# Graph attention on one core: tiles regrouped from one head to all four, and half a leaky relu on VectorE

## The diff under test

A unit becomes one chunk with all four heads (48 units), and a tile covers 125 key nodes for the four heads: bank pair 0 holds heads 0 and 1, pair 1 heads 2 and 3. The 96 rows of the next chunk are made one chunk ahead, 5 or 4 a tile, none in the tiles 0, 22 and 23 (tiles are numbered from 0); the ring has three banks. All of chunk 0's 96 rows come ahead of the first tile. The value sums of the four heads lie in the four column groups, so that four transposes a chunk replace the summing of groups. Maxima are turned by TensorE, and VectorE makes the shift. In pair 1 ScalarE does the leaky relu of one bank (head 2); for head 3 VectorE makes `4 * max(s, 0)` and TensorE adds `s` again by a fifth score matmul. The weighing comes behind both masks. Two preparation steps fall to each of the first three chunks of a graph, in tiles 21 to 23.

```diff
-LEAD = 2
+RING = 3
+NEXT_ROWS = (0,) + (5, 4) * 9 + (5, 5, 5) + (0,) * 2
...
             def leaky(t):
                 act.wait_ge(tile_scores, t + 1)
-                act.activation(tile_ps[t % 2][0:ROWS, :, 0:SPAN], tile_ps[t % 2][0:ROWS, :, 0:SPAN], ACT.Prelu,
+                banks = slice(0, 2 - t % 2)
+                act.activation(tile_ps[t % 2][0:ROWS, banks, 0:SPAN], tile_ps[t % 2][0:ROWS, banks, 0:SPAN], ACT.Prelu,
                                scale=1.0 / SLOPE, alpha=SLOPE).then_inc(tile_leaky, 1)
...
+            for chunk in range(ALL_CHUNKS):
+                for t in range(TILES):
+                    quad = chunk * TILES + t
+                    leaky(2 * quad)
+                    leaky(2 * quad + 1)
+                    exps(2 * quad)
+                    exps(2 * quad + 1)
+                    if t == 0 and chunk >= 1:
+                        copy_sums(chunk - 1)
...
+            def tile_positive(quad):
+                dve.wait_ge(tile_scores, 2 * quad + 2)
+                dve.tensor_scalar(tile_ps[1][0:ROWS, 1, 0:SPAN], tile_ps[1][0:ROWS, 1, 0:SPAN],
+                                  0.0, 1.0 / SLOPE - 1.0, ALU.max, ALU.mult).then_inc(tile_relu, 1)
...
+            for chunk in range(ALL_CHUNKS):
+                for t in range(TILES):
+                    rows = rows_in(chunk, t)
+                    for i in rows[0:1]:
+                        row_masked_max(chunk + 1, i)
+                    tile_positive(chunk * TILES + t)
+                    for i in rows[1:]:
+                        row_masked_max(chunk + 1, i)
+                        if i == SLOTS - 1:
+                            row_maxima(chunk + 1)
...
             def ring_free(n):
-                if n >= 2:
-                    pe.wait_ge(row_emptied, n - 1)
+                if n >= RING:
+                    pe.wait_ge(row_emptied, n - RING + 1)
...
+            def tile_mask(chunk, t, half):
+                n = 2 * (chunk * TILES + t) + half
+                if t == 0 and half == 0:
+                    pe.wait_ge(shift_loaded[chunk % 2], (chunk // 2 + 1) * 16)
+                pe.wait_ge(tile_leaky, n + 1)
+                if half == 1:
+                    pe.wait_ge(tile_relu, n // 2 + 1)
+                    pe.matmul(tile_ps[1][:, 1, 0:SPAN], k_sb[:, chunk // CHUNKS % 2, 3, t * ROWS:t * ROWS + WIDE],
+                              q_sb[:, chunk % 2, 3, 0:SPAN], start=False, stop=True, skip_group_check=True)
+                for r in range(BLOCKS):
+                    for e in range(2):
+                        last = pe.matmul(tile_ps[half][:, e, r * ROWS:(r + 1) * ROWS],
+                                         pen[:, chunk % 2, r, t * ROWS:t * ROWS + WIDE],
+                                         diag[:, chunk % 2, r, 2 * half + e, :], start=False, stop=True,
+                                         skip_group_check=True)
+                last.then_inc(tile_masked, 1)
...
+                for r in range(BLOCKS):
+                    last = pe.transpose(row_ps[n % RING][0:ROWS, r * 128:(r + 1) * 128],
+                                        sums[:, r * ROWS:(r + 1) * ROWS], ident[:, :])
...
-                    tile_score(u, 2 * d)
-                    for r, g in slots[0:1]:
-                        row_score(w, r, g)
-                    tile_score(u, 2 * d + 1)
-                    for r, g in slots[1:2]:
-                        row_score(w, r, g)
-                    tile_mask(u, 2 * d)
-                    if d > 0:
-                        weigh(u, d - 1)
-                    elif u > 0:
-                        weigh(u - 1, QUADS - 1)
-                    tile_mask(u, 2 * d + 1)
-                    for r, g in slots[2:4]:
-                        row_score(w, r, g)
+                    tile_score(chunk, t, 0)
+                    for i in rows[0:1]:
+                        row_score(chunk + 1, i)
+                    tile_score(chunk, t, 1)
+                    for i in rows[1:3]:
+                        row_score(chunk + 1, i)
+                    tile_mask(chunk, t, 0)
+                    for i in rows[3:]:
+                        row_score(chunk + 1, i)
+                    tile_mask(chunk, t, 1)
+                    if t > 0:
+                        weigh(chunk, t - 1)
+                    elif chunk > 0:
+                        weigh(chunk - 1, TILES - 1)
```

More of the change, by code:

```diff
@@ L143, in gat_kernel, with steps_in, rows_in, row_of @@
         block = ctx.enter_context(nc.Block())
-        SHIFT_STEPS = 6
+        SHIFT_STEPS = 5
         POOL_STEPS = 5 + BLOCKS
+        ROW_START = [sum(NEXT_ROWS[:t]) for t in range(TILES + 1)]
+        def steps_in(chunk):
+            b, c = divmod(chunk, CHUNKS)
+            return [(b + 1, 2 * c), (b + 1, 2 * c + 1)] if b + 1 < B and 2 * c < STEPS else []
+        def rows_in(chunk, t):
+            return range(ROW_START[t], ROW_START[t + 1]) if chunk + 1 < ALL_CHUNKS else range(0)
+        def row_of(chunk, i):
+            if chunk == 0:
+                return i // CHUNKS % BLOCKS, i // (BLOCKS * CHUNKS), i % CHUNKS
+            return i // (HEADS * CHUNKS), i // CHUNKS % HEADS, i % CHUNKS
+        def ring_order():
+            yield "X", 0, 0
+            for s in range(STEPS):
+                if s + 1 < STEPS:
+                    yield "X", 0, s + 1
+                yield "Q", 0, s
+                yield "V", 0, s
+            for i in range(SLOTS):
+                yield "row", 0, i
+            yield "max", 0, 0
+            for chunk in range(ALL_CHUNKS):
+                for t in range(TILES):
+                    for i in rows_in(chunk, t):
+                        yield "row", chunk + 1, i
+                    if t == 1 and chunk >= 1:
+                        yield "final", chunk - 1, 0
+                    if t == TILES - 2 and chunk + 1 < ALL_CHUNKS:
+                        yield "max", chunk + 1, 0
+                    if t >= TILES - 3:
+                        for b, s in steps_in(chunk):
+                            yield "XQV"[t - (TILES - 3)], b, s
+            yield "final", ALL_CHUNKS - 1, 0
+        SLOT = {key: n for n, key in enumerate(ring_order())}
         def alone(engine, semaphore, value):
@@ L150, in alone @@
             engine.sem_inc(passed, 1)
[L155 to L179, removed]
         @block.sync
@@ L198, in store_parts, with parts_all_stored @@
                                  parts[:, k % 2, t, :]).then_inc(parts_stored[k % 2], 16)
[L200 to L211, removed]
+            def parts_all_stored(b):
+                for a in range(2):
+                    sp.wait_ge(parts_stored[a], (b + 1) * (STEPS // 2) * 48)
             def load_adj(i):
@@ L222, in load_q @@
                 if chunk >= 2:
-                    sp.wait_ge(tile_scores, (chunk - 1) * HEADS * PAIRS)
+                    sp.wait_ge(tile_masked, (chunk - 1) * TILES * 2)
                 for lo, rows in ((0, 48), (48, 48), (96, 32)):
@@ L272, in _, with move_shift @@
-            for i in range(2):
-                load_adj(i)
+            def move_shift(chunk):
+                a = chunk % 2
+                sp.wait_ge(shift_step, (chunk + 1) * SHIFT_STEPS)
+                sp.dma_start(shift_dram[a, :, :].rearrange("k (g p) -> g k p", p=ROWS), shift_parts[:, a, :, :]
+                             ).then_inc(shift_stored, 16)
+                sp.wait_ge(shift_stored, (chunk + 1) * 16)
+                if chunk >= 2:
+                    sp.wait_ge(tile_masked, (chunk - 1) * TILES * 2)
+                sp.dma_start(diag[ROWS:128, a, :, :, :].rearrange("k r h p -> k (r h p)"), shift_dram[a, :, :]
+                             ).then_inc(shift_loaded[a], 16)
@@ L283, in _ @@
                 load_adj(i)
-            for chunk in range(2):
-                load_x(chunk)
-            move_shift(0)
+            for r in range(BLOCKS):
+                sp.dma_start(bias_rows[:, r, :],
+                             bias.rearrange("a b h o -> (a b) (h o)").broadcast_to([ROWS, HEADS * OUT])
+                             ).then_inc(bias_loaded, 16)
+            load_x(0)
             for i in range(4, 6):
                 load_adj(i)
-            for u in range(UNITS):
-                chunk, h = divmod(u, HEADS)
+            move_shift(0)
@@ L291, in _ @@
+            for chunk in range(ALL_CHUNKS):
                 b, c = divmod(chunk, CHUNKS)
-                if u + 1 < UNITS:
-                    move_shift(u + 1)
-                if h == 0 and chunk + 1 < ALL_CHUNKS:
+                if chunk + 1 < ALL_CHUNKS:
                     load_q(chunk + 1)
[L296 to L306, removed]
-                    parts_all_stored(b + 1)
-                if c == 3 and b + 1 < B:
-                    load_k(b + 1, h)
-                if h == 2 and chunk >= 1:
-                    store_out(chunk - 1)
-                    if chunk + 1 < ALL_CHUNKS:
-                        load_x(chunk + 1)
+                    load_adj((chunk + 1) * BLOCKS + 2)
@@ new lines, in _ @@
```

(212 more changed lines are left out.)

265 lines of the change are left out of this document (86 added, 179 removed).

## What the kernel has to compute

```python
feats = jnp.einsum('bnf,hfo->bhno', h, kernel)
f_self = jnp.einsum('bnf,hfd->hbnd', h, attention_kernel)
f_other = jnp.einsum('bnf,hfd->hbdn', h, attention_kernel_2)
scores = jnp.einsum('hbnd,hbdm->hbnm', f_self, f_other)
masked = a_h * scores
masked = jnp.where(masked >= 0, masked, 0.2 * masked) / jnp.sqrt(jnp.float32(ATT))
masked = masked + jnp.where(a_h == 0, jnp.float32(-1000000000.0), jnp.float32(0.0))
attn = jax.nn.softmax(masked, axis=-1) * jnp.where(a_h == 0, 0.0, 1.0)
node_features = relu(attn @ feats + bias)
x = layernorm(x + node_features)
```

## Baseline

| what | engine | count | busy us | mean ns of one |
|---|---|---|---|---|
| all | PE | 39072 | 4902.1 (92%) | |
| all | ACT | 4801 | 4402.1 (82%) | |
| all | DVE | 10132 | 3130.2 (58%) | |
| tile scores L632 | PE | 4608 | 1347.2 | 374 |
| mask and shift L646 | PE | 18432 | 1448.5 | 220 |
| rows L620 | PE | 4608 | 1556.5 | 378 |
| weighing L661 | PE | 9216 | 1205.1 | 595 |
| column groups L672 | PE | 1536 | 187.7 | 265 |
| leaky relu L436, 1000 columns | ACT | 2304 | 2190.6 | 987 |
| exponential L444, 1000 columns | ACT | 2304 | 2317.4 | 1006 |
| sums copied L452 | ACT | 192 | 111.7 | 582 |
| masked maximum L504 | DVE | 4608 | 2902.6 | 676 |

### Its profile

How to read it: one execution, slowest core, us unless ns; L and a number is a source line. 1 busy time by engine, 2 the same in 40 slices (tenths; PEclk the granted TensorE clock), 3 DMA queues, 4 the chain that set the end, 5 groups by cost and what they waited for, 6 DMA issues and landing times.

```text
span 5355.3 us, 101350 instructions
## 1 busy us (share of the span) xinstructions
PE 4902.1 (92%) x39072; PEld 2275.8 (42%) x39072; DVE 3130.2 (58%) x10132; ACT 4402.1 (82%) x4801; POOL 1383.2 (26%) x1893
## 2 busy tenths in 40 slices
PE   5999999999999999899998999989999999999997
PEld 2444444444444444444444444444444444444443
DVE  4555556655565556555565556555556556556553
ACT  0778887888878888788887888878888788888887
POOL 4222222222232222222222222222222223222221
PEclk9999999999999999999999999999999999999999
DMA  5323332242323332233323242322423223323220
GB/s 121 86 65 77 75 72 68 65 94 58 78 66 71 86 77 59 65 86 75 78 57 85 62 94 59 77 68 58 101 52 78 70 69 88 75 54 78 52 54 3
DMA packets 261484, 382.65 MB, mean 71 GB/s; under 512 B 189321, under 2 KB 232905, under 8 KB 237001
## 3 DMA queue, kind: packets, MB, share of 16 engines
q1 hardware_dynamic: 261000, 376.18, 30.3%
HBM read 350.58 MB, written 25.54 MB: 70 GB/s over the span
## 4 chain that ended last, share of the span: by engine, by line
PE 72%; ACT 10%; DVE 9%; issue 7%; DMA 1%; SPq 1%; POOL 0%; DVEq 0%; POOLq 0%
PE tile L646 25%; PE sums_ps L661 21%; PE row L620 13%; DVE unread L504 8%; PE tile L632 8%; ACT tile L436 8%; PE final_ps L672 3%; ACT sums L452 2%; PE row L599 1%; PE row L606 1%; DMA x_prep<-in_x 1%; DVE block_max L504 1%; PE row L591 1%; SPq L236 0%; DMA adj_in<-in_adj 0%
## 5 line engine op out<-in xcount | busy, mean ns | idle before, releaser
L504 DVE CUSTOM_DVE_ANT_0 unread<-row,pen 125x500 bf16<-125x500 f32 x4608 | 2902.6, 676 | 2051.5 <-PE row L620 2035.0
L444 ACT ACTIVATE probs<-tile 125x1000 f32<-125x1000 f32 x2304 | 2317.4, 1006 | 522.4 <-PE tile L646 522.4
L436 ACT ACTIVATE tile<-tile 125x1000 f32<-125x1000 f32 x2304 | 2190.6, 987 | 416.0 <-PE tile L632 415.2
L620 PE MATMUL row<-k_sb,q_sb 128*128 128x500 bf16 x4608 | 1556.5, 378 | 177.0 <-DVE block_max L504 55.9
L646 PEld LDWEIGHTS tile<-diag,pen 128*128 128x128 bf16 x18432 | 1056.2, 98 | 1484.1 <-ACT tile L436 1410.9
L646 PE MATMUL tile<-diag,pen 128*128 128x125 bf16 x18432 | 1448.5, 220 | 146.3 <-ACT tile L436 137.8
L632 PE MATMUL tile<-q_sb,k_sb 128*128 128x500 bf16 x4608 | 1347.2, 374 | 6.3 <-ACT probs L444 6.3
L661 PE MATMUL sums_ps<-probs,v_sb 125*32 125x500 f32 x9216 | 1205.1, 595 | 1.1 <-ACT probs L444 1.1
L362 POOL TENSOR_SCALAR shift_rest<-max_rows 4x125 f32<-4x125 f32 x192 | 123.9, 645 | 2636.9 <-DMA max_rows<-row_maxima 2636.9
L620 PEld LDWEIGHTS row<-k_sb,q_sb 128*128 128x128 bf16 x4608 | 400.8, 97 | 911.0 <-DVE block_max L504 781.5
L346 POOL TENSOR_SCALAR pen<-adj_in 125x3000 bf16<-125x3000 f32 x192 | 517.0, 2693 | 524.3 <-issue 458.6
(11 more groups left out here) (40 smaller groups left out, 881.5 us busy)
## 6 DMA issues: line engine op xcount, KB each, us to landing
adj_in<-in_adj SPq DMA_DIRECT2D x192, 1312.5 KB
adj_in<-in_adj SPq DMA_DIRECT2D x192, 152.3 KB
k_sb<-qk_parts SPq DMA_DIRECT2D x256, 93.8 KB, 4.3
qk_parts<-parts SPq DMA_DIRECT2D x144, 125.0 KB
q_sb<-qk_parts SPq DMA_DIRECT2D x96, 187.5 KB, 3.2
x_prep<-in_x SPq DMA_DIRECT2D x48, 125.0 KB
q_sb<-qk_parts SPq DMA_DIRECT2D x48, 125.0 KB, 3.9
x_in<-in_x SPq DMA_DIRECT2D x48, 125.0 KB
```

What stands on the lines that cost most here:

```text
L436: act.activation(tile_ps[t % 2][0:ROWS, :, 0:SPAN], tile_ps[t % 2][0:ROWS, :, 0:SPAN], ACT.Prelu, scale=1.0 / SLOPE, alpha=SLOPE).then_inc ...
L444: act.activation(probs[0:ROWS, quad % 2, 2 * half:2 * half + 2, :], tile_ps[t % 2][0:ROWS, :, 0:SPAN], ACT.Exp, scale=SLOPE / ATT ** 0.5). ...
L504: dve.tensor_tensor_reduce(out=unread[:, n % 2, :], in0=row_ps[n % 2][0:ROWS, 0:SPAN], in1=pen[0:ROWS, chunk % 2, r, g * SPAN:(g + 1) * SPAN],
L620: pe.matmul(row_ps[n % 2][:, 0:SPAN], q_sb[:, chunk % 2, h, r * ROWS:r * ROWS + WIDE], k_sb[:, b % 2, h, g * SPAN:(g + 1) * SPAN], start=T ...
```

## Expected

TensorE's stream in program order, with its waits inside tiles, was to set the time: chunks of 106 us make 5090, with start 165, steps 210 and chunk ends 50 about 5510 us, 5320 to 5640 in 8 of 10 cases.

## On the chip

The edit cost 2.2% of the run time.

The kernel after takes 5477.01 us, the median of 4 runs (5473.85 to 5481.12), against 5357.94 us before (5355.75 to 5362.1, 4 runs). The ratio is 1.0222 with a 95% interval of [1.0204, 1.0239]: it is slower by 119 us. The profiled execution has a span of 5474.2 us and a granted TensorE clock of 0.986.

What follows compares the result with a forecast made beforehand.

Steps and rivals of the forecast that it cites:

- TensorE's stream in program order sets the time: Whole kernel: TensorE's instruction order bounds it; before, 1152 quads of 4.16 us make 4792 of the 5355 us.
- a fifth score matmul of 0.21 us a tile costs 242 us: Tile's TensorE stream: the added score matmul takes 0.21 us in each of 1152 tiles, 242 us.
- In tiles with five rows the fifth row waits for VectorE: Five-row tiles: bank freed about 2.85 us into the tile, against 2.45 when TensorE would be there; tile 4.75 us.
- Tiles with four and with no rows: Time of a tile making four or no rows for the next chunk: 4.13 and 3.92 us.
- TensorE was to lose 0.26 us ahead of the first masks: Tile's start: first mask follows first scores by 1.73 us, only 1.47 us of work fits between; 0.26 us lost.
- Chunks of 106 us and 50 us for their 48 ends: Twelve five-row, nine four-row and three rowless tiles make 106 us a chunk, 5090 in all; 48 chunk ends add 50.
- start about 165: Kernel start, with 96 rows ahead of it: grows by some 40 us, to about 165.
- steps about 210: Preparation steps: 42 of some 5 us make 210, VectorE waiting for GpSimd between two steps of a chunk.
- The 144 ends saved, some 190 us: Ends of units, 192 becoming 48: some 190 us saved, not enough to pay for the fifth matmul and the waits.
- Other way: Tiles: leaky relu and ring don't hold TensorE, 1152 of 3.87 us, about 4880 us; faster by over 0.2% had 0.13.

## Review

### Why the prediction was right

Forecast were 5510 us, with 5320 to 5640 as the range, and slower with a chance of 0.84. Measured were 5477 us against 5358. The main cause is that giving VectorE half a leaky relu lengthens TensorE's path through a tile instead of relieving it: with the leaky relu back on ScalarE alone, and no fifth score matmul, the regrouped kernel took 5030.4 us, 447 us less than the whole change. The regrouping gained 331 us and the split lost 447. Of the 447, 362 lie in chunks of 106.72 us where there were 99.18, and 90 in the preparation steps for the next graph (two in each of 21 chunks), which took 196 us where they took 106.

A "row" below is one of the transposed score matmuls that a tile makes for the next chunk, five, four or none a tile; VectorE reads each from a ring of three banks.

- *TensorE's stream in program order sets the time, and a fifth score matmul of 0.21 us a tile costs 242 us.* Right. With that matmul left out and every wait kept (head 3 then lacks the scores that the matmul adds back), the kernel took 5255.6 us, 221 less, and tiles with five and with four rows both became 0.21 us shorter.
- *In tiles with five rows the fifth row waits for VectorE, which has its new pass between the first and the second maximum: 4.75 us.* Right; 4.73 us. The fifth row was to start 2.85 us into the tile, where TensorE would have been ready at 2.45; in the median it starts at 2.77, ready at 2.35, so the wait is 0.42 us where 0.40 had been forecast. The pass took 682 ns where 670 had been assumed. With the fifth row behind the second masks, the work unchanged, these tiles fell to 4.29 us and the kernel to 5233.7 us, 243 less. The Trainium skill, in "VectorE: DVE Perf Modes", section "Why PSUM operands drop a tier", says that an fp32 operation with a PSUM operand gets no faster mode. This trace has 682 ns for the pass and 673 for a maximum over as many elements, both from PSUM; no run here has such a pass without a PSUM operand, so it doesn't test the rule.
- *Tiles with four and with no rows: 4.13 and 3.92 us.* Close; 4.08 with four rows. One term was a little large: TensorE was to lose 0.26 us ahead of the first masks and loses 0.19. In the median the last matmul ahead of them starts 1.28 us into the tile and takes 0.21, and the masks start at 1.68, where 1.73 had been taken. Without rows the tiles take 4.03, 4.00 and 4.46. The last tile of a chunk has the 4.46 since VectorE makes the shift ahead of its pass, a delay that the forecast left out.
- *Chunks of 106 us and 50 us for their 48 ends; start about 165, steps about 210.* Chunks without steps, their ends included, have a median of 106.72 us, 5123 in 48, against the 5140 forecast. The start was mis-sized most: it was to grow by some 40 us, to about 165, and grew by 23, the first leaky relu starting at 145.3 us instead of 122.7. Steps cost 196 us, 14 less than assumed. These three make 5464 us; the chunks right behind those with steps add 8, and the last chunk with its tail 2 over the median of a chunk, which is the span of 5474.2. So all the terms came out a little too large, none by more than 20 us, and none made up for another.
- *The 144 ends saved, some 190 us, don't pay for the fifth matmul and the waits.* Right in its conclusion, low in its size. A chunk fell from 104.93 to 99.18 us with the regrouping alone, 276 us in 48. By the trace of before, 5.1 us a chunk lay beyond 24 tiles or quads of 4.16 us: the four ends of units, in each of which the chain has 0.88 us of waiting and 0.58 us of copying the sums. With the regrouping alone 0.5 us lies beyond 24 of 4.11. So the ends saved some 218 us (48 x 4.55) and the pace of a tile 58 (48 x 24 x 0.05). What remains of the 331 us are the preparation steps, 182 to 106 us, less 24 us of a longer start. How the 4.55 us of ends and the 76 us of steps divide over the parts of the regrouping (shift on VectorE, transposes, third bank) no run separates.
- *Other way: the leaky relu and the ring don't hold TensorE, about 4880 us.* Nothing of it happened in the kernel as it is. Repeating the mask weights for two heads didn't make the masks faster: from the first of eight to a row's matmul behind them the timeline has 0.47 us before and 0.46 after, and to the weighing behind them 0.56 and 0.55, though four weights are now used twice each where there were eight. All eight weight loads are still issued.

What the split should have brought: a leaky relu of ScalarE fell from a mean of 987 to 779 ns, 0.42 us for the two of a tile. In four-row tiles that was worth 0.24 us, 4.11 against 3.87 with the fifth matmul left out, and the fifth matmul took 0.21 of it back (4.08). In five-row tiles the split lost 0.62 us, and twelve of those a chunk make 7.4 of the 7.5 us that a chunk lost (106.72 less 99.18).

### What to carry to other kernels

Before an operation is moved off a slack engine, write out one period of the busiest engine's stream in program order, with each wait's time of release beside it: what matters is where the moved piece stands in the receiving engine's order. Here VectorE was busy 58% of the time, and a 0.68 us pass between two of its maxima still cost 243 us, since it delayed the release of a bank that TensorE wanted next; moving one row's matmul behind the masks took that back. Even so mended the split loses: 5233.7 us against 5030.4 without it. And a split that makes the bound engine repeat work (0.21 us a tile) must first save more than that on the path.

### What the runs showed of the hardware

- A short stop of TensorE was paid more than once. It stood 2.42 us ahead of one matmul; the granted clock was 1.00 until then, 0.90 over the stop and 0.58 over the next 3.5 us (a half-rate level, 1.2 GHz, for most of it), and the weighing took 1.74 us instead of 0.97. With a second buffer between VectorE and GpSimd the stop was 1.05 us and the clock, in the profiled run, 0.997 in the mean where it had been 0.986. That run was 79.5 us shorter, of which the shorter stop by itself accounts for 29 (21 times 1.36); the other three runs of that kernel, at 0.992 or 0.993, were 16 to 22 us slower than it. The Trainium skill, in "TensorE: Matmul & The Clock Gate", section "What's actually happening", says that the clock is at half rate after idleness and is released by activity. This case's stretches agree.
- The distance of the 500-column bf16 matmuls from one to the next is 0.21 us in each chain shown. The same page of the Trainium skill, in its section "Back-to-back issue gap", has two figures: columns divided by 2.4 plus 2.5 ns for a matmul by itself, an estimate of 211 ns here, and a sustained 131 ns for 512 columns in a stream of weight loads and matmuls. The trace agrees with the first and not with the second.
